# A graph layer with two sorted batches of edges: another schedule for the small batch's running maxima

### Which function is being tuned?

```python
neighbors = input_matrix[edge_trg]                        # 100000 edges, 6250 nodes, 256 features
neighbors_repr = jax.nn.relu(neighbors @ fc_w + fc_b)
aggregated = jax.ops.segment_max(neighbors_repr, edge_src, num_segments=n_nodes)
aggregated = jnp.maximum(aggregated, 0.0)
y = jnp.concatenate([input_matrix, aggregated], axis=1) @ weights_matrix
x = _layernorm(x + y, axis=-1)
```

### Which lines change?

Two constants of the schedule: five rounds instead of three are due before the first step, and each step of a lane adds 1.6 instead of 1.15.

```diff
-E_FIRST = 3
-E_PER_STEP = 1.15
+E_FIRST = 5
+E_PER_STEP = 1.6
 E_ROWS_DONE = 6
 E_TURNED_DONE = 4
```

### Where does the old version spend its time?

How to read it: one execution, slowest core, us unless ns; L and a number is a source line. 1 busy time by engine, 2 the same in 40 slices (tenths; PEclk the granted TensorE clock), 3 DMA queues, 4 the chain that set the end, 5 groups by cost and what they waited for, 6 DMA issues and landing times. The chain is left out here.

```text
span 1267.6 us, 10637 instructions
## 1 busy us (share of the span) xinstructions
PE 326.8 (26%) x1844; PEld 223.9 (18%) x1844; DVE 798.3 (63%) x1975; ACT 241.0 (19%) x729; POOL 882.0 (70%) x902
## 2 busy tenths in 40 slices
PE   5861111113112112112112112112112112112396
PEld 4751111102101011011011011011011011011374
DVE  7997998997145555555555555555555555556497
ACT  3537787101000000000000000000000000000166
POOL 0017777748777777777777777777777777777773
PEclk9985555555655555555555555555555555555699
DMA  8525555543366666666666666666666666666455
GB/s 208 176 92 180 183 187 187 193 133 113 110 201 219 221 204 218 218 201 218 221 203 221 217 210 218 213 207 217 216 209 216 216 207 221 212 208 218 145 181 183
DMA packets 86007, 247.94 MB, mean 196 GB/s; under 512 B 19319, under 2 KB 27489, under 8 KB 85982
## 3 DMA queue, kind: packets, MB, share of 16 engines
q0 software_dynamic: 42592, 116.32, 32.1%
q1 hardware_dynamic: 43076, 130.96, 28.6%
q10 hardware_dynamic: 314, 0.40, 0.1%
HBM read 131.19 MB, written 116.41 MB: 195 GB/s over the span
## 5 line engine op out<-in xcount | busy, mean ns | idle before, releaser
L541 POOL DMA_INDIRECT ring<-h_rows,nbr_now x660 | 635.0, 962 | 201.0 <-issue 195.5
L1318 DVE SCALAR_TENSOR_TENSOR runmax<-runmax,same_now,ring 128x256 f32<-128x256 f32 x660 | 321.5, 487 | 394.9 <-DMA ring<-h_rows,nbr_now 377.5
L706 PE MATMUL tp<-hot_i,hot_p 128*128 128x50 bf16 x660 | 35.5, 218 | 594.2 <-DVE hot_i L1295 594.2
L517 POOL DMA_INDIRECT ring<-h_rows,e_sorted x125 | 132.3, 1058 | 41.3 <-issue 35.6
L706 PEld LDWEIGHTS tp<-hot_i,hot_p 128*128 128x128 bf16 x660 | 29.5, 119 | 624.9 <-DVE hot_i L1295 624.9
L918 DVE TENSOR_TENSOR base<-base 128x192 f32<-128x192 f32 (+6 forms) x353 | 117.7, 334 | 5.1
L919 DVE TENSOR_TENSOR base<-base 128x192 f32<-128x192 f32 (+6 forms) x353 | 116.3, 329 | 0.0
L592 ACT COPY xt<-xt_ps 128x250 f32<-128x250 f32 x150 | 55.2, 368 | 319.7 <-PE xt_ps L566 273.7
L683 PE MATMUL mm_ps<-w_cat,xt 128*125 128x256 f32 x200 | 100.9, 656 | 23.1 <-ACT xt L592 23.1
L1293 DVE TENSOR_TENSOR hot_p<-bp,node_p 128x1920 bf16<-128x1920 f32 x44 | 94.7, 2153 | 6.6 <-issue 5.9
L836 ACT COPY nbr_now<-nbr 128x15 int32 (+1 forms) x44 | 8.9, 204 | 450.9 <-DVE runmax L1318 439.5
(11 more groups left out here) (169 smaller groups left out, 513.0 us busy)
## 6 DMA issues: line engine op xcount, KB each, us to landing
running_max<-runmax SPq DMA_DIRECT2D x132, 512.0 KB
running_max<-runmax SPq DMA_DIRECT2D x44, 384.0 KB, 3.2
early_running_max<-runmax SPq DMA_DIRECT2D x24, 640.0 KB, 3.4
ring<-h_rows,nbr_now POOLq DMA_INDIRECT x660, 3.1
x_again<-in_x SPq DMA_DIRECT2D x50, 125.0 KB
agg<-in_x SPq DMA_DIRECT2D x10, 560.0 KB
out_y<-base SPq DMA_DIRECT2D x10, 560.0 KB
h_rows<-runmax SPq DMA_DIRECT2D x9, 560.0 KB
```

The source lines that it names most:

```text
L517: pool.indirect_dma_start(ring[:, r % E_SLOTS, :], None, h_dram[0:NODES, :], bass.IndirectOffsetOnAxis(ap=e_nbr[:, r:r + 1], axis=0)).then ...
L541: pool.indirect_dma_start(ring[:, h * HR + r, :], None, h_dram, bass.IndirectOffsetOnAxis(ap=nbr_now[:, h, r:r + 1], axis=0)).then_inc(s_r ...
L706: ins = pe.matmul(cnt_ps, hot_p[:, h, r, :], hot_i[:, h, r, :], start=False, stop=False, skip_group_check=True)
L1318: dve.scalar_tensor_tensor(out=runmax[:, slot, :], in0=runmax[:, slot - 1 if slot else 2 * HR - 1, :], scalar=same_now[:, h, r:r + 1], in1 ...
```

### What were the times without the change?

| | |
|---|---|
| median of three runs | 1268.23 us (1268.1 to 1269.03) |
| profiled execution: its own time | 1269.51 us |
| its span | 1267.6 us |
| GpSimd busy | 882.0 us, 70% |
| VectorE busy | 798.3 us, 63% |
| TensorE busy | 326.8 us, 26% |
| ScalarE busy | 241.0 us, 19% |

### What happened to the run time?

New time over old: 1.0095, so slower.

| | before | after |
|---|---|---|
| median | 1268.58 us (1268.1 to 1269.03, 4 runs) | 1280.49 us (1278.03 to 1283.42, 4 runs) |
| ratio, 95% interval | | 1.0095 (1.0073 to 1.0117) |
| profiled execution: its own time, its span | 1269.51, 1267.6 us | 1279.95, 1278.1 us |

The changed kernel is 0.95% slower. The timeline of GpSimd answers to the earlier trace rows: the last small gather, the first result gather, two long ones, and the first gather of the large batch. In the brackets, `<-issue` means that the engine waited for nothing that the profile shows.

A forecast was written before the change was run, and what follows sets the result against it. The prediction took GpSimd's issue of gathers to bound the kernel. A later start of the result gathers (+10.4), a longer first one (about +5) and less disturbed gathers (about -3) summed to +12.4: 1280.5 us, between 1273 and 1286.

The forecast's parts named there:

- GpSimd bounds the kernel: GpSimd's gather stream: every microsecond by which the result gathers start later was to reach the end.
- VectorE already reaches rows before they land: VectorE in the large sort: rows asked for sooner come no sooner, so it stands and the sort slips.
- 17.8 us of other work: VectorE, level 15 after its third step to the end of e_node_at: 26.9 us before, 17.8 without its 19 maxima.
- The last small gather ends at 261.86: End of the small batch: rows land near 264.8, five maxima bring 267.2, result gathers start near 285.0, +10.4 us.
- The first result gather meets all of level 16's unbroken sort steps, +5: First result gather: took 4.40 us beside unbroken sort steps before, now meets all of level 16's, about +5 us.
- Gathers less disturbed by a standing VectorE, -3: Gathers on GpSimd: a standing VectorE was to disturb them less, about -3 us.
- The prediction's way to a faster kernel: Small gathers fall to 0.94 plus 0.30 us while VectorE stands, last ends some 14 earlier: about 1264 us; faster 0.07.
- The large sort ends about 16 us later: End of the large sort on VectorE: about 16 us later, still covered by the result gathers.
- The sum of +12.4: Whole kernel: result gathers' later start +10.4, level 16's steps about +5, less disturbed gathers about -3 us.

### Why was the prediction right, term by term?

The main cause of the loss is one wait. GpSimd's stream of gathers sets the time of the kernel, and it has one long idle gap, between the small batch's gathers and the gathers of their results. The change made that gap 13.9 us longer (26.65 instead of 12.77), because the index table for the result gathers, `e_node_at`, is computed between levels 15 and 16 of a sort that had slipped. In the profiled executions the result gathers started 9.5 us later and the large batch's gathers 10.0 us later, of 10.5 us in the whole span.

- *GpSimd bounds the kernel: every microsecond by which the result gathers start later reaches the end.* Right here, 9.5 us at the start and 10.5 at the end, but not to the microsecond in general. In the kernel before with only `e_node_at` computed one level later, they started 17.1 us later and the large batch's gathers 12.9 us later, since only one result gather was long beside the sort there (9.02 us) instead of two (13.16 us together).
- *VectorE already reaches rows before they land; a faster schedule makes it stand, and the sort behind it slips.* Right. It stood 26.0 us instead of 10.7 for the small batch's rows, and `e_node_at` was ready at 283.38 instead of 267.70 us, 15.7 later.
- *From the last maximum to the end of e_node_at, 17.8 us of other work remain.* Right: 283.38 - 265.42 = 17.96.
- *The last small gather ends at 261.86, its rows land 2.9 us later, five maxima follow and end at 267.2; with the 17.8 us the result gathers start at 285.0.* Close in the number, not in the path. The last maximum ended at 265.42 and the result gathers started at 284.15, +9.5 instead of +10.4. The 2.9 us to landing count from a gather's start and not from its end, so that the prediction's own rows gave 263.3 for the landing and not 264.8. In the changed kernel the last small gather ran from 256.47 to 257.50, and its rows were not waited for: the last of VectorE's 16 waits for rows ended at 247.66, and the five maxima came with the first three steps of level 15 between them, from 260.96 on. It was the sum of those waits that made `e_node_at` late, not the landing of the last rows.
- *The first result gather meets all of level 16's unbroken sort steps, +5.* This term was mis-sized: from the first result gather to the first gather of the large batch it was 65.9 us instead of 65.4, so +0.5. The kernel before spent 4.40 and 8.76 us in two long gathers there, the changed one 6.64 and 7.94; the prediction added level 16's steps in full, but two gathers got through (0.94 and 1.05) ahead of the first long one, and the second long one was shorter than before.
- *Gathers less disturbed by a standing VectorE, -3.* Not shown as a mechanism. In the profiled execution of the changed kernel the 125 gathers took 167.2 us, from 90.3 to 257.50, against 170.1 before. But with the same schedule of maxima, only with `e_node_at` moved, they took 170.2 (91.1 to 261.30). It may be scatter between executions; the first gather too began 1.5 us earlier. The prediction's way to a faster kernel, gathers 1.24 us apart while VectorE stands, did not come about either: they were 1.34 us apart on average instead of 1.36.
- *The large sort ends about 16 us later, covered by the result gathers.* Right: it ended 14.4 us later, and the large batch's first gather waited for nothing but its issue. With `e_node_at` moved out of the way, and VectorE standing 29.5 us, the kernel lost only 0.15% (1272.16 us beside 1269.45).

The sum of +12.4 stood against +11.9 in the medians and +10.4 in the profiled executions. That it came so close is in part luck: of the terms +5 and -3 the first measured +0.5 and the second is not shown, so that the two errors nearly cancelled. The mechanism does not rest on that. That the cause itself is the wait is shown from both sides. Moving `e_node_at` ahead in the changed kernel brought the ratio to the kernel before from 1.0095 to 1.0015; moving it back by one level in the kernel before, with the old schedule of maxima, gave 1.0091 (1281.14 us). Of the two constants the rate does it: 1.6 per step with three rounds due at the start gave 1.0104 (1281.98 us), five rounds at the start with 1.15 per step 1.0025 (1273.17 us).

What stays open: the 0.15% that remained with `e_node_at` moved ahead. In that run's profiled execution the span was 2.6 us longer than before; 0.5 us of it stand at the start of the large batch (340.55 against 340.05), about 1 us came within the large batch's gathers and about 1 us behind them. Differences of that size lie within the scatter of the kernel before (1267.1 to 1272.98 us in 19 runs), and their cause was not followed up.

### What carries over to other kernels?

A schedule that asks for work earlier than its data can land turns into waiting in program order, and all that stands behind it on the same engine slips; before raising such a rate, look whether the consumer already waits for its producer. Then ask what else waits for that engine: here it was not the sort's own end, which had room, but a small table that another engine needed to go on. Follow the bottleneck engine's longest idle gap and name every one of its conditions, since when one condition comes earlier another may end the wait.

### What did the runs show of the hardware?

Some of the gathers that GpSimd issues last as long as VectorE's arithmetic beside them runs without a pause, and end some 0.8 us after its first pause. In the changed kernel the gather that began at 286.76 ended at 293.40; VectorE's sort steps overlapped from one to the next until 292.24 + 0.32 = 292.56, and the next one starts at 292.60 (first two rows). The third row is the last step of the sort:

```profile
292.24 0.32 DVE L919 TENSOR_TENSOR base<-base 128x128 f32<-128x128 f32 x1
292.60 0.33 DVE L918 TENSOR_TENSOR base<-base 128x128 f32<-128x128 f32 x1
...
316.06 0.32 DVE L919 TENSOR_TENSOR base<-base 128x128 f32<-128x128 f32 x1
```

The same again at the sort's end: VectorE's last step ended at 316.38, and the gather of 7.94 us at 317.20, 0.82 later. The kernel before shows it in its own places, where VectorE paused at 278.20 and the gather of 4.40 us ended at 279.03, and where the sort ended at 301.98 and the gather of 8.76 us at 302.81:

```profile
277.87 0.33 DVE L919 TENSOR_TENSOR base<-base 128x128 f32<-128x128 f32 x1
278.23 0.33 DVE L918 TENSOR_TENSOR base<-base 128x128 f32<-128x128 f32 x1
...
301.64 0.34 DVE L919 TENSOR_TENSOR base<-base 128x128 f32<-128x128 f32 x1
```
```profile
294.05 8.76 POOL L528 DMA_INDIRECT agg<-early_running_max,e_node_at  x1 [0.31 <-issue]
```

All twelve result gathers longer than 2 us in the six traces ended 0.82 to 0.84 us after such a pause or after the sort's end. Not every gather beside unbroken arithmetic is held: in the changed kernel VectorE ran without a pause from 283.41 to 292.56, and the gathers that began at 284.15 and 285.40 took 0.94 and 1.05 us; only the third was held. What decides which one is held stays open.

The Trainium skill, SBUF — State Buffer, section "Who interferes with whom", says that a VectorE instruction with two inputs in SBUF contends with a GpSimd instruction that reads SBUF. These traces fit that: the sort steps beside the long gathers have both inputs in SBUF, and the gathers take their indices from `e_node_at`, which lies there. They add that the four long gathers named here reached over 14 to 31 such instructions in a row and not over one. No run here took the sort steps apart to test it alone.
